# Wide attention: transposes on 64-row halves directly behind the scores, and their copies directly behind the maximum

## The edit

The eight transposes of a step become sixteen, each on 64 query rows (half r) of one head, with a 64 x 64 identity; half r goes to PSUM bank r. They stand right behind `score` and ahead of `contexts`, and wait for both products of GpSimd at once. Each turned head is then two blocks of 64 columns in two banks, and `contexts` reads it as such. On VectorE `copy_turned(n)` moves from the head of step n + 1 to the place behind `maximum(n + 1)`, and the first `keep` now stands ahead of `invert(n, 1)`.

```diff
--- before.py
+++ after.py
@@ -1839,7 +1839,7 @@
                     for h in range(2):
                         first = (2 * c + h) * DKW
                         last = nc.tensor.matmul(heads[rows(h), c * S:(c + 1) * S], v_sb[:, b % 4, o, first:first + DKW],
-                                                probs_t[:, n % 2, h, c * S:(c + 1) * S], start=True, stop=True)
+                                                probs_t[:, n % 2, :, (CH * h + c) * DKW:(CH * h + c + 1) * DKW], start=True, stop=True)
                 last.then_inc(s["pv_done"], 1)
 
             def project_out(n):
@@ -1857,23 +1857,25 @@
             def turn(n):
                 if not real(n):
                     return
+                pe.wait_ge(s["prob_done"], 2 * n + 2)
                 for h in range(2):
-                    pe.wait_ge(s["prob_done"], 2 * n + h + 1)
                     for c in range(CH):
-                        last = nc.tensor.transpose(scores[n % 2][:, h * 512 + c * S:h * 512 + (c + 1) * S],
-                                                   probs[:, n % 2, h, c * S:(c + 1) * S], st.ident[:, :])
-                    last.then_inc(s["t_done"], 1)
+                        for r in range(2):
+                            at = r * 512 + (CH * h + c) * DKW
+                            last = nc.tensor.transpose(scores[n % 2][:, at:at + DKW], probs[rows(r), n % 2, h, c * S:(c + 1) * S],
+                                                       st.ident[rows(r), rows(r)])
+                last.then_inc(s["t_done"], 2)
 
             for n in range(-4, NO + 1):
                 todo = fills(n)
                 for f in todo[:2]:
                     make(f)
                 score(n + 1)
+                turn(n)
                 contexts(n - 1)
                 for f in todo[2:]:
                     make(f)
                 project_out(n - 1)
-                turn(n)
 
         @block.scalar
         def _(act):
@@ -1991,10 +1993,10 @@
             normalise(0)
             for n in range(-4, NO + 2):
                 todo = fills(n)
-                copy_turned(n - 1, 0)
-                copy_turned(n - 1, 1)
+                for f in todo[:1]:
+                    keep(f)
                 invert(n, 1)
-                for f in todo[:2]:
+                for f in todo[1:2]:
                     keep(f)
                 if n % 2 == 1 and n >= 3:
                     add_result((n - 3) // 2)
@@ -2002,6 +2004,8 @@
                 if n % 4 == 3:
                     normalise((n + 5) // 4)
                 maximum(n + 1)
+                copy_turned(n, 0)
+                copy_turned(n, 1)
                 for f in todo[2:]:
                     keep(f)
                 invert(n + 1, 0)
```

## The program it belongs to

```python
def _L1_xattn_ref(q, k, v, w_q, w_k, w_v, w_o):
    H, D_K = 16, 64
    b, n, _ = q.shape
    qh = (q @ w_q.T).reshape(b, n, H, D_K).transpose(0, 2, 1, 3)      # kh, vh alike
    scores = jnp.einsum('bhid,bhjd->bhij', qh, kh) / math.sqrt(D_K)
    scores = jnp.where(causal[None, None], scores, -jnp.inf)
    attn = jax.nn.softmax(scores, axis=-1)
    out = jnp.einsum('bhij,bhjd->bhid', attn, vh)
    return out.transpose(0, 2, 1, 3).reshape(b, n, H * D_K) @ w_o.T

x = x + jnp.tanh(g_xattn[1]) * _L1_xattn_ref(_layernorm(x, axis=-1), ctx_1024, ctx_1024, ...)
```

## Where the time went without the edit

| | |
|---|---|
| time, median of 3 runs | 1874.23 us (1871.02 to 1875.43) |
| profiled execution | 1871.81 us, span 1869.9 us |
| the score products of the stage (L1825) | start at 347.7 us, the last at 787.9 us |
| from 450 to 700 us: PE, PEld busy | 250.00 us, 197.06 us |
| from 450 to 700 us: DVE, ACT, POOL busy | 160.42 us, 140.09 us, 73.52 us |
| granted TensorE clock from 345 to 790 us | 1.00 |
| longest wait of PEld from 450 to 700 us | L1853 for the heads copy L1903: 8.4 us, 18 times |

### Profiler output for the unedited kernel

The page is one execution under the profiler, slowest core; times in us unless marked ns, Lnnn a source line. Parts: engine busy times, 40 slices in busy tenths (PEclk is TensorE's granted clock), DMA queues, the critical chain, the costliest instruction groups (busy, mean ns, idle before and its releaser), DMA issues. The chain is left out here.

```text
span 1869.9 us, 45870 instructions
## 1 busy us (share of the span) xinstructions
PE 1708.4 (91%) x17153; PEld 1123.4 (60%) x17168; DVE 1122.8 (60%) x2430; ACT 857.7 (46%) x2143; POOL 615.1 (33%) x1050
## 2 busy tenths in 40 slices
PE   4999969899999999858979999979999989996897
PEld 2555554587787777656665555546777745553443
DVE  5677667566666666553276766652232256777886
ACT  3555426455555555525445344434343345443332
POOL 4466409222323223300013565400000035664350
PEclk9999959999999999959999999979999999998998
DMA  4000050000000000010010000000000010000001
GB/s 112 2 3 3 2 145 5 9 7 8 4 7 7 4 7 5 1 45 23 23 40 12 3 3 3 3 1 1 1 0 0 0 46 2 3 2 2 1 0 45
DMA packets 47715, 27.49 MB, mean 15 GB/s; under 512 B 10928, under 2 KB 44464, under 8 KB 47536
## 3 DMA queue, kind: packets, MB, share of 16 engines
q1 hardware_dynamic: 42800, 24.64, 4.7%
q10 hardware_dynamic: 4736, 0.35, 0.2%
HBM read 22.88 MB, written 2.10 MB: 13 GB/s over the span
## 5 line engine op out<-in xcount | busy, mean ns | idle before, releaser
L771 DVE TENSOR_REDUCE neg_max<-scores 128x8 f32<-128x1024 f32 x192 | 235.0, 1224 | 133.5 <-PE scores L560 48.9
L1777 POOL TENSOR_TENSOR probs<-probs,inverse 128x512 f32<-128x512 f32 x128 | 133.3, 1041 | 329.9 <-DVE inverse L1978 329.9
L528 PE MATMUL scores<-k_diag,q_all 32*128 32x512 f32 x768 | 216.0, 639 | 0.9 <-DVE dropped L2112 0.9
L542 PE MATMUL turned<-q_diag,k_all 32*128 32x512 f32 x768 | 216.4, 638 | 0.0
L706 ACT ACTIVATE probs<-turned 128x1024 f32<-128x1024 f32 x128 | 131.1, 1024 | 176.5 <-PE turned L574 176.5
L412 POOL TENSOR_TENSOR k_diag<-k_all,hmask 128x512 f32<-128x512 f32 x96 | 100.0, 1043 | 325.8 <-ACT k_all L681 290.5
L1912 ACT ACTIVATE probs<-scores,neg_max 128x128 f32<-128x128 f32 x512 | 180.7, 386 | 5.3 <-DVE neg_max L1970 5.3
L1478 ACT ACTIVATE hidden_f<-hb_f,b_f 128x512 f32<-128x512 f32 x128 | 88.0, 687 | 129.4 <-PE hb_f L1425 129.2
L1434 PEld LDWEIGHTS yb_f<-w_f,hidden_f 128*128 128x128 f32 x1024 | 119.2, 192 | 14.8 <-issue 14.8
L1434 PE MATMUL yb_f<-w_f,hidden_f 128*128 128x128 f32 x1024 | 119.3, 275 | 0.0
L1425 PE MATMUL hb_f<-xn_all_f,w_f 128*128 (+1 forms) x256 | 117.3, 602 | 0.0
(11 more groups left out here) (306 smaller groups left out, 3646.0 us busy)
## 6 DMA issues: line engine op xcount, KB each, us to landing
ctx_t<-in_ctx_t_dram SPq DMA_DIRECT2D x24, 256.0 KB, 3.2
w_f<-in_L_ffn_W_dram SPq DMA_DIRECT2D x16, 256.0 KB, 3.2
x_state<-in_x_dram SPq DMA_DIRECT2D x4, 512.0 KB, 8.4
ctx_t<-in_ctx_t_dram SPq DMA_DIRECT2D x16, 128.0 KB, 2.1
out_dram<-x_state SPq DMA_DIRECT2D x4, 512.0 KB, 5.4
w_f<-in_L_ffn_We_dram SPq DMA_DIRECT2D x1, 1024.0 KB, 6.6
taps_f<-in_L_ffn_conv_w_dram SPq DMA_DIRECT2D x1, 768.0 KB, 6.8
w_e_f<-_ffn_expert_weights_dram SPq DMA_DIRECT2D x1, 512.0 KB, 4.4
```

The lines of the kernel that those rows point to most:

```text
L528: last = nc.tensor.matmul(scores[pair][:, (g % 2) * 512:(g % 2 + 1) * 512], cols(q_all, b, S)[quad_rows(g), :], k_diag[quad_rows(g), b % 2 ...
L542: nc.tensor.matmul(turned[:, (g % 2) * 512:(g % 2 + 1) * 512], cols(k_all, b, S)[quad_rows(g), :], q_diag[quad_rows(g), b % 2, :, :].rearr ...
L771: v.tensor_reduce(neg_max[:, b % 2, 8 * pair:8 * pair + 8], scores[pair][:, :].rearrange("p (h k) -> p h k", k=S), axis=X_AXIS, op=ALU.max ...
L1777: nc.gpsimd.tensor_tensor(p4, p4, inverse[:, n % 2, CH * h:CH * h + CH].unsqueeze(2).to_broadcast([P, CH, S]), ALU.mult).then_inc(s["prob_ ...
```

## Forecast, written ahead of the run

The prediction took TensorE, without idle time mid-stage, as the bound in wide attention: 1.1 us gained less 0.85 us of ring waits per four steps, times 16 = 4 us, plus perhaps 1 us from VectorE, giving 1869 us, range 1855 to 1889.

## Measured

The kernel needs nearly the same time, 0.16% less.

The changed kernel took 1869.15 us (median of 20 runs) against 1872.09 us of the kernel before (20 runs): 0.9984 of it, 95% interval 0.9977 to 0.9991. That is 3 us less. The profiled execution of the changed kernel is one of its slower ones (1872.55 us); it reached the wide attention 2.5 us later than the profiled one before. Inside the stage the two traces compare well: from the first transpose of x to the first product of the next stage's router it took 806.5 - 337.7 = 468.8 us, before 806.9 - 335.2 = 471.7 us. The 2.9 us between them match the gain of the medians. Behind the stage, where the code is the same, this execution took 1.1 us longer (1064.1 against 1063.0 us); no run shows the cause of that.

What follows compares the result with a forecast made beforehand.

Steps and rivals of the forecast that it cites:

- the mechanism in the middle of the stage: Wide attention: cheaper half transposes shorten TensorE's steps, while a tighter ring through GpSimd makes two steps of four wait.
- the sum: Wide attention: 1.1 us gained less 0.85 us of waits, 0.25 us in four steps, times 16 = 4 us.
- the gain of the shape: Wide attention, TensorE: half transposes instead of whole ones save 0.28 us a step, 1.1 us in four steps.
- The transposes' own time: Wide attention, TensorE: sixteen halves at 0.034 to 0.04 us, 0.6 us a step against 0.88 us.
- VectorE's copies: Wide attention: copies leave the head of the step, where they held back one inverse; perhaps 1 us in all.
- The strongest way to a slower kernel: Wide attention: halves stay at 0.055 us, ring waits stand alone, 14 us more, 1888 us; slower overall had chance 0.31.
- The ring and its waits: Wide attention: TensorE waits 0.5 to 0.6 us turning x, 0.2 to 0.3 us with extra q copy; other steps just meet.

## Looking back

### Why the prediction was right

It gave 1869 us with 1855 to 1889 us; the kernel took 1869.15 us, against 1872.09 us before. The direction and the range held, and so did the mechanism in the middle of the stage. The exact hit is luck. The forecast was a gain of 5 us from the 1874.23 us known then, and 2.9 us were measured; the kernel before came out 2.1 us faster in 20 runs than in those three. And in the sum the gain of the shape was put too low and the cost at the ends of the stage was left out, which pull in opposite directions. The gain of 0.16% is clear of the noise, but small: it says little for the largest of the three chances, 0.48 for faster.

**Main cause.** In the 14 steady groups of four steps the kernel gained 0.56 us a group, 7.84 us. The sixteen half transposes cost TensorE 0.49 us a step instead of 0.88 us, which would be 1.53 us a group; but two steps of each four now wait for GpSimd's second product, because the transposes stand ahead of the contexts, and that takes back 0.41 + 0.56 = 0.97 us. Another 4.9 us goes at the two ends of the stage, 3.1 us of it because TensorE's clock was low in the last products, which leaves 2.9 us. With nothing changed but the two calls swapped, so that the contexts stand ahead of the transposes, the kernel took 1858.75 us, 0.9928 of before.

**The transposes' own time: right in kind, sized too low.** The prediction took 0.034 to 0.04 us a record, 0.6 us a step and a gain of 0.28 us. The records came 0.033 us apart. The gain was 0.38 us a step (6.99 to 6.61 us and 7.87 to 7.49 us where nothing waits), because directly behind the scores the halves find the array already split in the same way and only 0.49 us is added. The same halves cost 0.65 us behind the contexts. In the old place, between two phases that use the whole array, they gained 0.23 us and lost 0.21 us of it at the two changes of shape, and the kernel took 1875.48 us, 1.0018 of before. In that run one step of four also waited 0.24 us for VectorE's copies, whose signal now comes once behind all the halves, so not all of its loss is the shape's. Still the gain belongs to the shape and its neighbour together, which the prediction did not say.

**The load of the weights.** The strongest way to a slower kernel was that the loads of 128 columns stay as long as they were and keep the halves at 0.055 us. The loads did stay: 139 ns for 64 rows, 141 ns for 128. But they overlap, so that the records come 0.033 us apart. The Trainium skill, TensorE: Matmul & The Clock Gate, LDWEIGHTS (loading the stationary operand), says that the columns set the time of a load and not the rows. The trace agrees, with 139 against 141 ns. In fp32 transposes in two row halves this did not set the pace.

**The ring and its waits: right in kind, one wait sized too low.** Heads copy, exponents, inverse, GpSimd's product, transposes, contexts and the next heads copy form a ring, in which each waits for the one before it. It was expected to make TensorE wait 0.5 to 0.6 us in the step that turns x, 0.2 to 0.3 us in the one where ScalarE copies an extra piece of q between its exponents, and not in the other two. Measured, against steps shortened by 0.38 us: 0.56 us (6.56 for 6.00), 0.41 us (7.04 for 6.63) and none. Letting the first eight halves go after GpSimd's first product took 0.24 us from each of the two steps, nothing from the others, and brought the kernel to 1861.73 us, 0.9937 of before. With the transposes behind the contexts both waits were gone.

**The ends of the stage: the step that was missing.** The sum multiplied four steps by 16. But in the last steps TensorE has less and at last nothing to make, and there the ring sets the step: 6.56 us where it was 6.29 us, twice. TensorE stood still for 1.53 and 2.96 us, its granted clock fell behind that to a mean of 0.58 in the last 11 us, and the last products took 7.62 us instead of 4.50 us. These 3.1 us are nearly all of the 3.3 us that the end lost. The start lost 1.6 us: the transposes of the first step wait 1.04 us for GpSimd, and before there was k to make in that time. Together the ends cost 4.9 us, against none in the sum. That the products were longer at the lower clock is read from the rows; no run held the clock up in that stretch to measure the end without it.

**VectorE's copies: sized too low.** They were put at perhaps 1 us for an inverse held back. With VectorE's order of before in the changed kernel, four steady steps changed by 0.05 us, but the end of the stage grew by 3.5 us, a part of it at the lower clock, and the kernel took 1874.22 us, 1.0004 of before against 0.9984. The direct copies matter where the scores of the next step come early, at the end.

### What to carry to other kernels

Before work is moved ahead of something that an engine's loop waits for, follow the ring that it enters: add up one full turn of it by rows, and hold it against the engine's own time for each kind of step, also for the last steps, where that time is short. A split matmul is cheapest next to phases that are split in the same way; between two whole ones most of its gain can go into the two changes of shape. Where a wait covers two results of a producer, wait for each where it is first needed. The same may hold for signals: with one signal behind all the halves in their old place, the next scores stood still for 0.24 us in one step of four.

### What the runs showed of the hardware

- Where half transposes stood between two whole-array phases, the phase ahead of them and the one behind became 0.10 and 0.11 us longer at the full clock, for the same work.
- Sixteen fp32 transposes of 64 x 128 in two row halves came 0.033 us apart, eight of 128 x 128 came 0.11 us apart. The halves cost 0.49 us behind 64-row score products and 0.65 us behind contexts, the whole ones 0.88 us between whole-array phases and 1.02 us between scores and contexts.
- At the end of a stage a reordering can cost clock as well as time: behind waits of 1.53 and 2.96 us for GpSimd the same contexts took 1.98 us and not 1.09, the same output products 2.08 us and not 1.16.
